# Second block of input rows loaded first, query weights centred earlier, feed-forward maxima and squares by chunk

## The chip, the cores and the metric

The kernel runs on one NeuronCore of a Trainium2 chip. The core has five engines that run on their own and meet at semaphores: TensorE (PE; matmuls, and transpositions as matmuls against an identity), VectorE (DVE), ScalarE (ACT), GpSimd (POOL) and SyncE (SP, which here only issues DMAs). ScalarE issues some DMAs too. The metric is the device time of one execution in microseconds; of several runs the median counts.

## The reference

Input are 32 batches of 100 rows of 512 numbers (x) and 32 contexts of 361 rows of 256 numbers. The last 16 context rows of each batch (called DCA) have weights of their own. Cut to what matters:

```python
# cross attention, 16 heads of 32 numbers
k_dca = ln(y_dca @ Wkd + bkd);  v_dca = y_dca @ Wvd + bvd
q = ln(layernorm(x) @ Wq + bq)              # ln: per head, with weight and bias
k = ln(y_main @ Wk + bk);       v = y_main @ Wv + bv
x = x + (attn(q, k, v) + attn(q, k_dca, v_dca)) @ Wo + bo

# feed-forward with quantised activations and ternary weights
def bitlinear(x, w):
    xn = x * rsqrt(mean(x * x) + 1e-6)
    scale = 127 / max(abs(xn))
    return (round(xn * scale) / scale) @ ternary(w).T
z = silu(bitlinear(layernorm(x), w1)) * bitlinear(layernorm(x), w2)   # 1408 wide
x = x + bitlinear(z, w3)
```

So each hidden row z needs two numbers before it can be quantised: its largest absolute value and its mean square, over 1408 columns.

## The kernel before

All engines run programs written out by hand. **Set-up** (first 105 us): the weights are loaded; the mean over each head's 32 columns is taken off the weights and biases of queries, keys and DCA keys (`centre`), so that the head's layernorm needs only a variance; from the query weights the mean over their rows is taken off as well (`flatten`, with column sums that TensorE makes in `sum_wq`). Weights and activations are then split into a high part, in a format that TensorE reads at full rate, and a low part, the rest: `high_w` on ScalarE, `low_w` on VectorE; the products are made of three matmuls each. The DCA keys and values of all batches are projected, normalised, turned (`turn_dca`), stored to memory and later loaded by batch.

**Attention** is a software pipeline over batches. Each engine has a `body(b)` (L825 on PE, L1185 on ACT, L1587 on DVE, L554 on POOL, L443 on SP) in which the pieces of several batches stand interleaved: the keys of batch b+2 are projected, the queries of b+1, the scores of b. The set-up's own pieces hang in the bodies of b = -3, -2, -1 and 0 under `if at(b, k)`. A key chunk goes: projection (L642, PE), bias (L1478, DVE), square (L1112, ACT), variance (L1483, DVE), inverse root (L504, POOL), normalising (L1490, DVE), turning (L726, PE), scale and bias (L1125, ACT), high part (L1500, DVE), low part (L501, POOL). An input tile of 125 rows is loaded (L398), turned (L691), split (L1101, L1450) and projected; its Xb buffers are four.

Order is set by each engine's program alone: an engine that waits holds all that stands behind it. SP's queue before the loop is: weights, first context block and first rows, more weights, second context block (waits until the first has been split), stores of DCA values and keys, loads of them for batch 0, and only then the second block of rows and the third of context rows.

**Feed-forward** (from about 1050 us): 25 tiles of 128 rows. For tile t the gate and up products are made in chunks of 512, 512 and 384 columns (L960); ScalarE makes the gate's silu (L1329), VectorE the product with up (`hidden`, L1773) into WS. Then VectorE takes the largest value (`z_max`, L1780), ScalarE the mean square (`square_z`, L1310), VectorE and POOL the factors (L1726 to L1737, L603), ScalarE quantises (`round_z`, L1317), TensorE turns the result (L973) and multiplies it with the third weights (L984) while the next tile's products run. Beside it the tile after next is normalised (L1754), squared (`square_t`, L1299) and its maximum taken (L1758).

Of the kernel before, what the change touches and what calls it, by code (L numbers as in the profile page):

```python
# [60 lines left out]
def build(nc, x, yT, ydT, wq, wk, wv, wkd, wvd, wo, bq, bk, bv, bkd, bvd, bo,  # L61
# [5 lines left out]
    with ExitStack() as ctx:  # L67
# [13 lines left out]
        def pair(name, shape, stack):  # L81
# [97 lines left out]
        fs = sb("fs", [P, 4, 2, 14])  # L179

# [19 lines left out]
        dk_done, dk_biased, dk_squared, dk_sum, dk_var, dk_log, dk_rstd, dk_normed = (  # L200
            sem("dk_" + n) for n in ("done", "biased", "squared", "sum", "var", "log", "rstd", "normed"))
# [33 lines left out]
        z_squared, z_largest, h_turned, h_ready, y_done, out_ready = (  # L235
            sem(n) for n in ("z_squared", "z_largest", "h_turned", "h_ready",
# [149 lines left out]
        def _(sp):  # L386
# [52 lines left out]
            load_x((0, 1))  # L439
            load_y((0, 2))  # L440
# [193 lines left out]
        def _(pe):  # L634
# [190 lines left out]
            def body(b):  # L825
# [33 lines left out]
                if query(next2):  # L859
                    freed((live(next2), k_biased, CH * num(next2) + 1))  # L860
                    turn_x(tile(next2), B)
                if live(prev):
                    context(prev, 3)
                if live(next2):
                    freed((live(prev), d_copied, num(prev) + 1), (live(next1), kt_full, CH * num(next1) + 2))
                    project_k(next2, 1, A)
                    if at(b, -2):
                        for t in (2, 3):
                            project_dca_k(t)
                        project_dca_v(0)  # L870
                        sum_wq()
# [147 lines left out]
        def _(act):  # L1019
# [48 lines left out]
            def rsqrt_dca():  # L1068
                act.wait_ge(dk_var, DT)
                act.activation(dlog[:, :, :], dvar[:, :, :], ACT.Ln).then_inc(dk_log, 1)  # L1070
                act.wait_ge(dk_log, 1)
# [8 lines left out]
            def affine_dca(t):  # L1080
                if t == 0:
                    act.wait_ge(norm_loaded, 16 * 5)
# [102 lines left out]
            def body(b):  # L1185
# [696 lines left out]
```

## Time and profile before

| | |
|---|---|
| median of 3 runs | 1310.24 us (1309.41 to 1313.18) |
| the profiled execution | 1306.65 us |
| its span, first to last instruction | 1304.8 us |
| mean granted TensorE clock | 0.946 |
| PE busy | 1165.5 us (89%) |
| DVE busy | 972.7 us (75%) |
| ACT busy | 932.7 us (71%) |
| POOL busy | 737.6 us (57%) |

The profile's strip of 40 equal slices (32.6 us each; a digit is the busy share in tenths) shows the three stages for TensorE: `5538888999999999999999999999877659999997`. The first three digits are the set-up, the long run of 9 is attention, the dip to 5 is the change-over to the feed-forward, the last nines are the feed-forward. A busy share is an average over stages with different limits; what one change is worth is read in its own stage, from the wait that ends last there.

### The profile page before, as it was taken

To read this page: it belongs to the slowest core of one execution; us is meant where nothing else is said; L and a number is where in the kernel's file an instruction comes from. 1 tells how busy PE (TensorE), PEld (TensorE's weight loads), DVE (VectorE), ACT (ScalarE), POOL (GpSimd) and SP (SyncE) were. 2 spreads that over 40 slices of the span, in tenths; PEclk is the share of its full clock that TensorE was granted. 3 is DMA by queue.
4 is the path that set the end of the run, shared out by engine and by line. 5 is a ranking of instruction groups with operands and counts; after the bars stand their busy time and mean duration, and the time that the engine had idled before them with its cause. 6 is when DMAs were issued, how large, how long until landed. Compare 5 with 4: busy or idle time off the path is not lost.

```text
span 1304.8 us, 30302 instructions
## 1 busy us (share of the span) xinstructions
PE 1165.5 (89%) x10276; PEld 836.4 (64%) x10276; DVE 972.7 (75%) x1929; ACT 932.7 (71%) x2246; POOL 737.6 (57%) x518
## 2 busy tenths in 40 slices
PE   5538888999999999999999999999877659999997
PEld 2326666777777777777777777777655425555554
DVE  5727756888988897789888888888764257777774
ACT  1326878777877777778777887788888447777775
POOL 2337655778777786678777877777731022222221
PEclk8769979999999999999999999999987579999999
DMA  6022343111111111111121111211133011111110
GB/s 208 32 85 75 84 140 95 38 34 32 38 32 32 40 33 37 34 31 26 36 49 33 24 32 33 51 24 24 45 94 106 23 53 61 54 57 56 50 55 33
DMA packets 76270, 69.29 MB, mean 53 GB/s; under 512 B 47704, under 2 KB 55896, under 8 KB 76120
## 3 DMA queue, kind: packets, MB, share of 16 engines
q1 hardware_dynamic: 71608, 49.02, 13.8%
q10 hardware_dynamic: 4512, 18.36, 4.5%
q8 instruction: 84, 1.38, 0.5%
q14 instruction: 66, 0.54, 0.1%
HBM read 51.09 MB, written 16.25 MB: 52 GB/s over the span
## 4 chain that ended last, share of the span: by engine, by line
PE 64%; ACT 15%; issue 7%; DVE 6%; POOL 5%; DMA 2%; ACTq 1%; SPq 0%; DVEq 0%; POOLq 0%
PE PJ L642 27%; PE PT L779 9%; PE Z L769 5%; PE CTX L794 5%; ACT Pb L1143 3%; PE Z L960 3%; ACT ZQ L1317 3%; ACT Zsq L1310 3%; PE CTX L812 2%; PE PJ L726 2%; PE PJ L984 2%; PE PT L973 2%; POOL kr L504 2%; ACT PTs L1157 1%; ACT Tsq L1299 1%
## 5 line engine op out<-in xcount | busy, mean ns | idle before, releaser
L504 POOL TENSOR_TENSOR kr<-kvar,half 128x16 f32<-128x16 f32 (+1 forms) x96 | 314.0, 3271 | 81.8 <-DVE kvar L1485 74.3
L1143 ACT ACTIVATE Pb<-Z,nmax 100x345 f32<-100x345 f32 x512 | 277.7, 556 | 20.6 <-DVE SD L1513 15.8
L1518 DVE TENSOR_REDUCE nmax<-Z 100x2 f32<-100x690 f32 x256 | 220.0, 869 | 42.4 <-PE Z L769 42.4
L1157 ACT ACTIVATE PTs<-PT 128x400 f32<-128x400 f32 (+1 forms) x384 | 193.7, 504 | 75.8 <-PE PT L779 72.3
L779 PE MATMUL PT<-ident,Pb 100*128 100x100 f32 (+1 forms) x1536 | 211.0, 261 | 33.1 <-ACT PTs L1157 32.5
L779 PEld LDWEIGHTS PT<-ident,Pb 100*128 100x128 f32 (+1 forms) x1536 | 168.0, 151 | 87.0 <-issue 52.0
L960 PE MATMUL Z<-W,XQT 128*128 128x512 fp8e4 (+1 forms) x600 | 128.7, 365 | 1.6 <-issue 0.8
L1143 ACT ACTIVATION_READ_ACCUMULATOR Pb<-Z,nmax 100x1 f32 x512 | 109.2, 213 | 0.0
L504 POOL TENSOR_TENSOR qr<-qvar,half 125x16 f32<-125x16 f32 x26 | 78.5, 3018 | 46.6 <-DVE qvar L1467 46.6
L501 POOL TENSOR_TENSOR KT0low<-KF,KT0high 128x512 fp32r<-128x512 f32 (+1 forms) x48 | 57.9, 1206 | 71.0 <-DVE KT0high L1500 71.0
L960 PEld LDWEIGHTS Z<-W,XQT 128*128 128x128 bf16 x600 | 58.9, 98 | 60.5 <-issue 4.9
L794 PE MATMUL CTX<-PTs,V 128*32 128x100 f32 (+1 forms) x3072 | 96.8, 261 | 0.3 <-ACT PTs L1157 0.3
L501 POOL TENSOR_TENSOR KT1low<-KF,KT1high 128x512 fp32r<-128x512 f32 (+1 forms) x48 | 58.8, 1225 | 62.9 <-DVE KT1high L1500 62.9
L794 PEld LDWEIGHTS CTX<-PTs,V 128*32 128x32 f32 (+1 forms) x3072 | 67.3, 113 | 24.6 <-issue 18.8
L603 POOL TENSOR_TENSOR fs<-fs,ones_half 128x2 f32<-128x2 f32 (+1 forms) x27 | 18.4, 680 | 111.5 <-DVE fs L1726 111.5
L1773 DVE SCALAR_TENSOR_TENSOR WS<-Z,fs,SG 128x512 f32<-128x512 f32 (+1 forms) x75 | 52.8, 704 | 35.3 <-ACT SG L1329 30.4
L1478 DVE TENSOR_TENSOR Kb<-PJ,Bk 128x512 f32<-128x512 f32 (+1 forms) x96 | 65.6, 684 | 17.9 <-PE PJ L642 8.2
L504 POOL TENSOR_TENSOR fs<-fs,half 128x1 f32<-128x1 f32 (+1 forms) x52 | 32.0, 615 | 78.4 <-DVE fs L1749 78.4
L1125 ACT ACTIVATE KF<-PJ,norm 128x512 f32<-128x512 f32 (+1 forms) x96 | 71.9, 749 | 0.9 <-ACT RW L1039 0.9
L1483 DVE TENSOR_REDUCE kvar<-Ksq 128x16 f32<-128x512 f32 (+1 forms) x96 | 65.0, 677 | 5.7 <-ACT Ksq L1112 5.6
L984 PE MATMUL PJ<-W,HQT 128*128 128x512 fp8e4 x275 | 68.7, 384 | 0.3 <-ACT HQT L1338 0.3
L1112 ACT ACTIVATE Ksq<-Kb 128x512 f32<-128x512 f32 (+1 forms) x96 | 60.0, 625 | 11.4 <-DVE Kb L1478 10.9
(216 smaller groups left out, 2988.0 us busy)
## 6 DMA issues: line engine op xcount, KB each, us to landing
Yf<-yT SPq DMA_DIRECT2D x32, 361.0 KB, 3.5
XC<-x_scratch SPq DMA_DIRECT2D x25, 256.0 KB, 2.8
out<-OUT SPq DMA_DIRECT2D x25, 256.0 KB, 2.0
Xb<-x SPq DMA_DIRECT2D x25, 250.0 KB
x_scratch<-X SPq DMA_DIRECT2D x25, 250.0 KB
RW<-w1r ACTq DMA_DIRECT2D x8, 704.0 KB, 4.2
RW<-w2r ACTq DMA_DIRECT2D x8, 704.0 KB, 4.1
RW<-w3r ACTq DMA_DIRECT2D x8, 704.0 KB, 4.1
```

The costliest lines, as they stand in the source:

```text
L501: pool.tensor_tensor(dst, full, high.bitcast(F32), ALU.subtract).then_inc(ready, 1)
L504: pool.tensor_tensor(dst, src, half[0:rows, 0:n], ALU.pow).then_inc(ready, 1)
L642: mm = pe.matmul(out_, l, r, start=n == 0, stop=n == len(terms) - 1)
L779: mm = pe.transpose(PT[0:ROWS[c], j * S1:j * S1 + S1], Pb[0:S1, g % 2, j, c * P:c * P + ROWS[c]], ident[0:S1, 0:S1])
L794: mm = pe.matmul(CTX[HD * j:HD * j + HD, g * S1:g * S1 + S1], V[b[1] % 2][0:K, c, HD * h:HD * h + HD], PTs[CH * (g % 2) + c][0:K, j * S1:j ...
L960: mm = pe.matmul(bank_[:, 0:NCOL[n]], XQT[t[1] % 2][:, c * P:c * P + P], W12[w][:, c * HID + NOFF[n]:c * HID + NOFF[n] + NCOL[n]], start=c ...
L984: mm = pe.matmul(YB[:, :], HQT[:, k * P:k * P + P], W3[:, k * QD:k * QD + QD], start=k == 0, stop=k == HC - 1)
L1125: act.activation(KF[(b[1] + c) % 2][:, :, 0:R], src, ACT.Identity, bias=KB_, scale=KW).then_inc(kt_full, 1)
L1143: act.activation(Pb[0:S1, g % 2, j, :], S[j][0:S1, 0:MAIN], ACT.Exp, bias=nmax[:, h:h + 1], accum_out=rsum[b[1] % 2][:, h:h + 1]).then_inc ...
L1157: act.activation(PTs[CH * (g % 2) + c][0:ROWS[c], :], PT[0:ROWS[c], 0:GROUP * S1], ACT.Copy).then_inc(pt_copied, 1)
L1478: dve.tensor_tensor(Kb[c][0:R, :], bk_[0:R, :], Bk[0:R, :], ALU.add).then_inc(k_biased, 1)
L1518: dve.tensor_reduce(nmax[:, h:h + 2], Z[0:S1, 2 * i:2 * i + 2, 0:MAIN], X, ALU.max, negate=True).then_inc(s_max, 1)
```

## The change

**Loads.** SP issues the second block of input rows right behind the weights and the third block of context rows in front of the DCA key stores. ScalarE's queue issues the key bias (Bk) with the first small loads, under their semaphore.

**Query weights.** TensorE sums their columns behind the turning of the first rows. VectorE flattens and centres them right behind the first normalised key chunk; the low half follows one stage earlier, as do those of the value weights. ScalarE takes the high halves of the value and output weights in the same early body, before the query weights'. The centring of the query bias moves to between two pairs of DCA keys, the spreading of the value bias to behind the first query bias.

**Feed-forward.** `z_max` becomes one reduction for each chunk of 512, 512 and 384 columns and one over the three results; `square_z` becomes three, with a sum over three results on VectorE.

```diff
@@ SP: before the loop
             load_w(wof, wo, wo_loaded)
+            load_x((0, 1))
             load_y((0, 1))
             sp.wait_ge(dv_copied, DT)
             sp.dma_start(vd_dram..., VD[:, :, :]).then_inc(d_stored, 16)
+            load_y((0, 2))
...
             load_dca((0, 0))
-            load_x((0, 1))
-            load_y((0, 2))
@@ PE: body
+                    if at(b, -2):                 # behind project_k(next2, 0, B)
+                        for t in (2, 3):
+                            project_dca_k(t)
...
+                    if at(b, -2):                 # behind turn_x(tile(next2), B)
+                        sum_wq()
...
                     if at(b, -2):                 # behind project_k(next2, 1, A)
-                        for t in (2, 3):
-                            project_dca_k(t)
                         project_dca_v(0)
-                        sum_wq()
...
-                        turn_dca(0)
-                        turn_dca(1)
                         for t in (1, 2, 3):
                             project_dca_v(t)
-                        turn_dca(2)
-                        turn_dca(3)
+                        for t in range(DT):
+                            turn_dca(t)
@@ ACT: loads and body
+            load_bias(Bk, bk, norm_loaded)
             act.wait_ge(wk_loaded, 16)
-            for dst, src in ((Bk, bk), (Bq, bq), (Bo, bo)):
+            for dst, src in ((Bq, bq), (Bo, bo)):
...
-                        high_w(Wq, wqf, wq_centred, 2, wq_high)
-                        high_w(Wv, wvf, wv_loaded, 16, wv_high)
...
                         square_dca(1)
+                        high_w(Wv, wvf, wv_loaded, 16, wv_high)
                 if query(next1):
                     high_x(tile(next1), A)
+                    if at(b, -1):
+                        high_w(Wo, wof, wo_loaded, 16, wo_high)
...
                         square_dca(2)
+                        high_w(Wq, wqf, wq_centred, 2, wq_high)
                         square_dca(3)
@@ ACT: feed-forward
-            def square_z(t):
+            def square_z(t, n):
                 k = t[1] % 4
-                act.wait_ge(z_done, 3 * tnum(t) + 3)
-                act.activation(Zsq, WS[:, k % 2, :], ACT.Square, scale=HID ** -0.5, accum_out=z_factor(t, SQUARES)).then_inc(z_squared, 1)
+                act.wait_ge(z_done, 3 * tnum(t) + n + 1)
+                r = slice(NOFF[n], NOFF[n] + NCOL[n])
+                act.activation(Zsq[:, r], WS[:, k % 2, r], ACT.Square, scale=HID ** -0.5, accum_out=zsum[:, k % 2, n:n + 1]).then_inc(z_squared, 1)
...
+                square_z(t, 0)
                 swish(t, 2)
+                square_z(t, 1)
                 if projects:
                     h_copy(prev, 2)
                 if prepares:
                     square_t(n)
-                square_z(t)
+                square_z(t, 2)
@@ DVE: feed-forward
+                    dve.wait_ge(z_squared, 3 * tnum(z) + 3)
+                    dve.tensor_reduce(z_factor(z, SQUARES), zsum[:, z[1] % 2, :], X, ALU.add).then_inc(z_summed, 1)
+                    dve.wait_ge(z_summed, tnum(z) + 1)
...
+                z_max(t, 0)
                 hidden(t, 1)
...
+                z_max(t, 1)
                 hidden(t, 2)
                 if prepares:
                     t_norm(n)
-                z_max(t)
+                z_max(t, 2)
                 if prepares:
                     t_max(n)
+                z_max_all(t)
```

Three places in the programs, as they come. VectorE in the set-up, from the first normalised key chunk on (Kb a chunk of keys, kr its inverse roots; wqf the query weights; dvar, dr and DK the variances, roots and normalised keys of the DCA rows; cmean scratch). Before:

```order
L1490 TENSOR_TENSOR Kb<-Kb,kr 128x512
L1403 TENSOR_REDUCE dvar<-VD 128x16
L1405 TENSOR_SCALAR dvar<-dvar 128x16
L1483 TENSOR_REDUCE kvar<-Ksq 128x16
L1485 TENSOR_SCALAR kvar<-kvar 128x16
L1403 TENSOR_REDUCE dvar<-VD 128x16
L1405 TENSOR_SCALAR dvar<-dvar 128x16
L1390 SCALAR_TENSOR_TENSOR wqf<-PT,wqf 128x2048
L1432 BN_STATS xstat<-Xb 125x6
```

VectorE at the same place now:

```order
L1495 TENSOR_TENSOR Kb<-Kb,kr 128x512
L1395 SCALAR_TENSOR_TENSOR wqf<-PT,wqf 128x2048
L1383 TENSOR_REDUCE cmean<-wqf 128x64
L1384 TENSOR_SCALAR cmean<-cmean 128x64
L1385 TENSOR_TENSOR wqf<-wqf,cmean 128x2048
L1488 TENSOR_REDUCE kvar<-Ksq 128x16
L1490 TENSOR_SCALAR kvar<-kvar 128x16
L1408 TENSOR_REDUCE dvar<-VD 128x16
L1410 TENSOR_SCALAR dvar<-dvar 128x16
L1400 TENSOR_TENSOR Wqlow<-wqf,Wqhigh 128x2048
L1408 TENSOR_REDUCE dvar<-VD 128x16
L1410 TENSOR_SCALAR dvar<-dvar 128x16
```

The flattening, the centring (which stood ten rows further down, behind the normalised DCA keys) and the low half of the query weights now stand in front of the last two variances of the DCA keys.

SP's queue from the output weights on (Yf the context rows, Xb the input rows, VB the DCA values of a batch). Before:

```order
L388 DMA wof<-wo 128x4x512
L402 DMA Yf<-yT 128x2x361
L433 DMA vd_scratch<-VD 128x4x512
L436 DMA kd_scratch<-KDThigh 128x4x512
L436 DMA kd_scratch<-KDTlow 128x4x512
L415 DMA VB<-vd_scratch 16x2x32 x8
L398 DMA Xb<-x 125x512
L402 DMA Yf<-yT 128x2x361
```

And now:

```order
L389 DMA wof<-wo 128x4x512
L399 DMA Xb<-x 125x512
L403 DMA Yf<-yT 128x2x361
L435 DMA vd_scratch<-VD 128x4x512
L403 DMA Yf<-yT 128x2x361
L439 DMA kd_scratch<-KDThigh 128x4x512
L439 DMA kd_scratch<-KDTlow 128x4x512
L416 DMA VB<-vd_scratch 16x2x32 x8
```

The second block of rows has moved past both stores and the eight value loads, the third block of context rows past the key stores.

ScalarE in the feed-forward, from one quantisation on (ZQ the quantised hidden row, SG the gate, XQT and HQT turned inputs, Tsq and Zsq squares). Before:

```order
L1317 ACTIVATE ZQ<-WS,fs 128x1408
L1329 ACTIVATE SG<-Z,fs 128x512
L1305 ACTIVATE XQT<-PJ 128x512
L1338 ACTIVATE HQT<-PT 128x512
L1338 ACTIVATE HQT<-CTX 128x512
L1329 ACTIVATE SG<-Z,fs 128x384
L1338 ACTIVATE HQT<-PT 128x384
L1299 ACTIVATE Tsq,fs<-TN 128x512
L1310 ACTIVATE Zsq,fs<-WS 128x1408
```

And now:

```order
L1320 ACTIVATE ZQ<-WS,fs 128x1408
L1332 ACTIVATE SG<-Z,fs 128x512
L1307 ACTIVATE XQT<-PJ 128x512
L1341 ACTIVATE HQT<-PT 128x512
L1341 ACTIVATE HQT<-CTX 128x512
L1313 ACTIVATE Zsq,zsum<-WS 128x512
L1332 ACTIVATE SG<-Z,fs 128x384
L1313 ACTIVATE Zsq,zsum<-WS 128x512
L1341 ACTIVATE HQT<-PT 128x384
L1301 ACTIVATE Tsq,fs<-TN 128x512
L1313 ACTIVATE Zsq,zsum<-WS 128x384
```

The one square over 1408 columns at the end of a tile's work has become three, of which two stand in front of the last gate and the last copy.

## Rows read from the trace of the kernel before

**Rows 1.** Windows: start:end, length, busy time of each engine (instructions), granted clock, DMA.

```profile
500.00:900.00 400.00, 393.99 (x4060) 305.12 (x4059) 335.70 (x675) 311.32 (x854) 306.19 (x168) 1.00 0.14 34
1098.00:1136.00 38.00, 36.64 (x204) 20.12 (x202) 29.73 (x62) 28.60 (x49) 9.63 (x22) 1.00 0.18 56
```

**Rows 2.** Waits, 0 to 135 us: total, times, longest.

```profile
PE PJ L691 <- DMA Xb<-x: 21.2, 1, 21.2
...
PE PJ L642 <- DVE Wqlow L1395: 12.6, 1, 12.6
```

**Rows 3.** The chain that ended last: start, duration, what.

```profile
62.29 5.47 PE PJ L642 x12
...
70.21 4.42 POOL qr L504
...
86.39 4.88 DMA Xb<-x
...
91.41 1.06 PE PJ L691 x4
```

**Rows 4.** Timeline, VectorE in the set-up: start, duration, operation, idle time before.

```profile
20.49 0.69 DVE L1378 TENSOR_REDUCE cmean<-Bk 128x16 f32<-128x512 f32 x1 [4.13 <-DMA bvT<-bvd]
...
32.36 0.69 DVE L1490 TENSOR_TENSOR Kb<-Kb,kr 128x512 f32<-128x512 f32 x1 [0.43 <-POOL kr L504]
...
35.61 2.29 DVE L1390 SCALAR_TENSOR_TENSOR wqf<-PT,wqf 128x2048 f32<-128x2048 f32 x1 [0.16 <-PE PT L684]
...
41.47 2.28 DVE L1378 TENSOR_REDUCE cmean<-wqf 128x64 f32<-128x2048 f32 x1
...
44.01 2.29 DVE L1380 TENSOR_TENSOR wqf<-wqf,cmean 128x2048 f32<-128x2048 f32 x1
...
71.77 0.68 DVE L1478 TENSOR_TENSOR Kb<-PJ,Bk 128x512 f32<-128x512 f32 x1
...
101.85 2.29 DVE L1395 TENSOR_TENSOR Wolow<-wof,Wohigh 128x2048 fp32r<-128x2048 f32 x1
```

**Rows 5.** Timeline, the other engines in the set-up.

```profile
48.65 1.04 PE L670 MATMUL Z<-ident,DK 128*128 128x128 f32 x8
...
49.34 1.90 ACT L1061 ACTIVATE Wqhigh<-wqf 128x2048 fp32r<-128x2048 f32 x1
...
53.70 2.91 POOL L504 TENSOR_TENSOR kr<-kvar,half 89x16 f32<-89x16 f32 x1 [5.05 <-DVE kvar L1485]
...
56.58 2.48 POOL L501 TENSOR_TENSOR KDTlow<-Yd,KDThigh 128x512 fp32r<-128x512 f32 x2
...
62.67 1.73 POOL L501 TENSOR_TENSOR Y1low<-Yf,Y1high 128x722 fp32r<-128x722 f32 x1 [3.61 <-DVE Y1high L1445]
...
68.59 0.50 PE L642 MATMUL PJ<-Wkhigh,Y1high 128*128 128x512 f32 x1 [0.17 <-DVE Qb L1459]
...
95.53 3.28 POOL L504 TENSOR_TENSOR kr<-kvar,half 128x16 f32<-128x16 f32 x1
```

**Rows 6.** The quantisation's line: count, shortest/median/longest in ns, first and last start.

```profile
L1317 ACT ACTIVATE ZQ<-WS,fs x25: 1468/1470/1471, 1070.0 to 1294.3; 128x1408 f32<-128x1408 f32 x25
```

**Rows 7.** Groups by line and shape, 980 to 1305 us: count | busy us, mean ns | idle before.

```profile
L1780 DVE TENSOR_REDUCE fs<-WS 128x1 f32<-128x1408 f32 x25 | 40.3, 1612 | 0.1
...
L1310 ACT ACTIVATE Zsq<-WS 128x1408 f32<-128x1408 f32 x25 | 34.1, 1366 | 0.0
...
L1758 DVE TENSOR_REDUCE fs<-TN 128x1 f32<-128x512 f32 x25 | 16.9, 676 | 0.1
...
L1299 ACT ACTIVATE Tsq<-TN 128x512 f32<-128x512 f32 x25 | 15.6, 622 | 18.7 <-DVE TN L1754 18.7
L1773 DVE SCALAR_TENSOR_TENSOR WS<-Z,fs,SG 128x384 f32<-128x384 f32 x25 | 15.4, 618 | 22.2 <-ACT SG L1329 18.7 <-PE Z L960 3.6
```

**Rows 8.** Timeline, one feed-forward tile.

```profile
1131.07 0.54 DVE L1754 TENSOR_SCALAR TN<-XC,fmv,fs 128x512 f32<-128x512 f32 x1
...
1131.99 0.62 ACT L1299 ACTIVATE Tsq<-TN 128x512 f32<-128x512 f32 x1
```

More of the change, by code:

```diff
@@ L179, in build @@
         fs = sb("fs", [P, 4, 2, 14])
+        zmax, zsum = (sb(n, [P, 2, 3]) for n in ("zmax", "zsum"))
         Z = ctx.enter_context(nc.psum_tensor("Z", [P, GROUP, 512], F32))
@@ L199, in build @@
             sem(n) for n in ("f_abs", "f_sum", "f_step", "f_rounded", "f_clipped", "f_quant"))
-        dk_done, dk_biased, dk_squared, dk_sum, dk_var, dk_log, dk_rstd, dk_normed = (
-            sem("dk_" + n) for n in ("done", "biased", "squared", "sum", "var", "log", "rstd", "normed"))
+        dk_done, dk_biased, dk_squared, dk_sum, dk_var, dk_rstd, dk_normed = (
+            sem("dk_" + n) for n in ("done", "biased", "squared", "sum", "var", "rstd", "normed"))
         dkt_done, dkt_high, dkt_low, dv_done, dv_copied, d_stored = (
@@ L234, in build @@
         gate_done, up_done, swish_done, z_done = (sem(n) for n in ("gate_done", "up_done", "swish_done", "z_done"))
-        z_squared, z_largest, h_turned, h_ready, y_done, out_ready = (
-            sem(n) for n in ("z_squared", "z_largest", "h_turned", "h_ready",
+        z_squared, z_summed, z_largest, h_turned, h_ready, y_done, out_ready = (
+            sem(n) for n in ("z_squared", "z_summed", "z_largest", "h_turned", "h_ready",
                              "y_done", "out_ready"))
@@ L1069, in rsqrt_dca @@
                 act.wait_ge(dk_var, DT)
-                act.activation(dlog[:, :, :], dvar[:, :, :], ACT.Ln).then_inc(dk_log, 1)
-                act.wait_ge(dk_log, 1)
+                act.activation(dlog[:, :, :], dvar[:, :, :], ACT.Ln).then_inc(dk_rstd, 1)
+                act.wait_ge(dk_rstd, 1)
                 act.activation(dr[:, :, :], dlog[:, :, :], ACT.Exp, scale=-0.5).then_inc(dk_rstd, 1)
@@ L1081, in affine_dca @@
                 if t == 0:
-                    act.wait_ge(norm_loaded, 16 * 5)
+                    act.wait_ge(norm_loaded, 16 * 6)
                     act.wait_ge(dv_done, DT)
@@ L1274, in body @@
                         square_dca(2)
+                        high_w(Wq, wqf, wq_centred, 2, wq_high)
                         square_dca(3)
+                        copy_dca_v(0)
                         rsqrt_dca()
-                        copy_dca_v(0)
                 if live(prev2):
@@ L1409, in refine_dca @@
                 d = cmean[:, 0:DT * H].rearrange("p (t h) -> p t h", h=H)
-                dve.wait_ge(dk_rstd, 1)
+                dve.wait_ge(dk_rstd, 2)
                 then(dve.tensor_tensor(d, dr[:, :, :], dr[:, :, :], ALU.mult))
@@ L1594, in body @@
                     var_k(next1, 2)
-                    if at(b, -1):
-                        centre_bias(Bq, 3)
-                        spread_bias_v()
                     norm_k(next1, 1)
                     if at(b, -1):
-                        low_w(Wq, wqf, wq_high, q_ready)
+                        low_w(Wv, wvf, wv_high, v_ready)
                 if live(next2):
@@ L1604, in body @@
                         low_w(Wk, wkf, wk_high, k_ready)
-                        dve.wait_ge(bias_loaded, 16 * 5)
+                        dve.wait_ge(norm_loaded, 16 * 6)
                         centre_bias(Bk, 1)
@@ L1615, in body @@
                     bias_q(tile(next1), B)
+                    if at(b, -1):
+                        spread_bias_v()
                 if live(prev):
@@ L1628, in body @@
                     if at(b, -2):
-                        dve.wait_ge(norm_loaded, 16 * 5)
                         centre_bias(Bkd, 2)
@@ L1668, in body @@
                     if at(b, -2):
-                        var_dca(2)
+                        flatten(wqf[:, :, :])
+                        centre(wqf[:, :, :], QC, wq_centred, 2)
                     var_k(next2, 1)
                     if at(b, -2):
+                        var_dca(2)
+                        low_w(Wq, wqf, wq_high, q_ready)
                         var_dca(3)
-                        dve.wait_ge(wq_loaded, 16)
-                        flatten(wqf[:, :, :])
                     if at(b, -1):
@@ L1698, in body @@
                         norm_dca(1)
-                        centre(wqf[:, :, :], QC, wq_centred, 2)
+                        dve.wait_ge(bias_loaded, 16 * 4)
+                        centre_bias(Bq, 3)
                         norm_dca(2)
@@ L1724, in means @@
                         dve.wait_ge(t_squared, tnum(e) + 1)
-                    dve.wait_ge(z_squared, tnum(e) - 1)
+                    z = shift(e, -2)
+                    dve.wait_ge(z_squared, 3 * tnum(z) + 3)
+                    dve.tensor_reduce(z_factor(z, SQUARES), zsum[:, z[1] % 2, :], X, ALU.add).then_inc(z_summed, 1)
+                    dve.wait_ge(z_summed, tnum(z) + 1)
                 dve.tensor_scalar(factor(e, MEAN), factor(e, SQUARES), RMS_EPS, None, ALU.add).then_inc(mean_done, 1)
@@ L1775, in hidden, with z_max, z_max_all @@
                                          op0=ALU.mult, op1=ALU.mult).then_inc(z_done, 1)
-            def z_max(t):
-                T, k = tnum(t), t[1] % 4
-                dve.wait_ge(z_done, 3 * T + 3)
-                dve.tensor_reduce(z_factor(t, LARGEST), WS[:, k % 2, :], X, ALU.max, apply_absolute_value=True).then_inc(z_largest, 1)
+            def z_max(t, n):
+                T, k = tnum(t), t[1] % 2
+                dve.wait_ge(z_done, 3 * T + n + 1)
+                dve.tensor_reduce(zmax[:, k, n:n + 1], WS[:, k, NOFF[n]:NOFF[n] + NCOL[n]], X, ALU.max, apply_absolute_value=True).then_inc(z_largest, 1)
+            def z_max_all(t):
+                T, k = tnum(t), t[1] % 2
+                dve.wait_ge(z_largest, 4 * T + 3)
+                dve.tensor_reduce(z_factor(t, LARGEST), zmax[:, k, :], X, ALU.max).then_inc(z_largest, 1)
             def finish(t):
@@ L1806, in tbody @@
                 if projects:
-                    dve.wait_ge(z_largest, tnum(t))
+                    dve.wait_ge(z_largest, 4 * tnum(t))
                 if not final(t):
@@ L1831, in _ @@
             last = (0, NT - 1)
-            dve.wait_ge(z_largest, NT)
+            dve.wait_ge(z_largest, 4 * NT)
             factors((0, NT + 1))
```

4 lines of the change are left out of this document (removed).

## The prediction

> **What bounds the kernel now.** I read the windows by stage first. From 500 to 900 us TensorE is busy for 393.99 of 400 us at a granted clock of 1.00, the upper of its two levels (2.4 GHz) [rows 1]. The change touches nothing there, so what it is worth lies in the set-up (the first 105 us) and in the feed-forward (from about 1050 us). In four tiles of the latter (1098 to 1136 us) TensorE is busy for 36.64 of 38.00 us [rows 1]: 0.34 us a tile is idle, and that is the most that a change which leaves TensorE's own work alone can give there.
>
> Second, the waits of the first 135 us. Two on TensorE stand out: 21.2 us in which the turning of the second block of input rows (PJ L691) waits for its DMA, and 12.6 us in which the first query projection (PJ L642) waits for the low half of the query weights [rows 2]. Third, the chain of waits, to see whether they lie on the path: they do. The projection runs from 62.29, the rows' DMA is issued at 86.39 and takes 4.88, the turning starts at 91.41 [rows 3]. So late an issue is SP's order: the load stands behind the stores of the DCA keys and the eight value loads.
>
> **The change, set-up.** I walk the new order with the durations of the old rows.
>
> *Key bias.* VectorE idles for 4.13 us until 20.49, until the last of five small loads has landed [rows 4]. The bias of the keys now comes with an earlier group, so this wait goes. ScalarE, however, now splits the value weights before the input rows: half the width of the 1.90 us row [rows 5], 1.0 us. Some 3 us are left, and the first normalised key chunk moves from 32.36 to 29.4 [rows 4]. The earlier bias load travels beside the first weights. What that costs them no row shows; between nothing and all of the 4.13, and I take nothing, since VectorE works on other weights until 16 us and that is the nearest cover.
>
> *Query weights.* Flattening and centring now follow that chunk at once: 0.69 for the chunk, then 2.29 + 2.28 + 2.29 with a small step of 0.26 between the last two (41.47 + 2.28 to 44.01) [rows 4]: done at 37.2 instead of 46.3. ScalarE's high half takes 1.90 [rows 5] (39.1), the low half as long as that of the output weights, same shape, 2.29 [rows 4]: 41.4. The projection's own input is ready 20 us sooner.
>
> *What is late next.* The DCA keys. Their last variance stood before the flattening at 35.61 [rows 4]; now it stands behind the low half, at 42.3 (41.4, and 0.9 for a pass over 512 columns and a small step). In the old order 14.1 us pass from there until TensorE has turned the last of them (48.65 + 1.04 [rows 5]); 4.8 of these were VectorE centring the query weights (41.47 to 46.30 [rows 4]), which is gone, and centring the query bias comes in with 1.6 (two passes over 512 columns, 0.69 each, and a small step). 42.3 + 14.1 - 4.8 + 1.6 = 53.2 is a late end, as TensorE waited for copies within the 14.1; I take 52. The turnings stand in front of the projection on TensorE, so it starts at 52, not 62.29: 10 us. It takes 5.47 [rows 3], and the biased queries are there at 58.2.
>
> *GpSimd's queue.* Before the keys of block 1 can be projected, GpSimd needs one inverse root (2.91), two low halves of DCA keys (2.48) and that of the block's context rows (1.73) [rows 5], together 7.1. The root started at 53.70 [rows 5]. Two weight splits on ScalarE (2.9 us) are gone from in front of it, but the copies before them end 2.3 later, as the turnings do: 53.1, and 60.2 with the 7.1. That is later than 58.2 and decides: the keys of block 1 start at 60.2, not 68.59 [rows 5], 8.4 us sooner. Their first chunk takes six matmuls, at most half of the twelve in 5.47, and 0.68 for the bias [rows 4]: the rows of block 1 are turned from 63.6, not 91.41.
>
> *What holds later.* GpSimd again: the low half of a key chunk (as a DCA half, 1.24), the query root (2.91 to 4.42 [rows 3, 5]), two DCA halves (2.48), another key chunk (1.24), the next key root (3.28 [rows 5]): from 60.2 to 71.4 or 72.9, where it was 98.8 (95.53 + 3.28). From there to the end of the low half of the output weights (101.85 + 2.29 = 104.1 [rows 4]) 5.3 us passed; now at most 1.9 less, since the high half of the output weights no longer stands in ScalarE's way there. So 74.8 to 78.2 instead of 104.1: 26 to 29 us. I take 27. Bounds: if only the late load goes, the turning could follow the bias at 71.77 + 0.68 [rows 4], 19.0 sooner; more than both waits, 33.8 [rows 2], it can't be.
>
> *Moved past queues.* SP issues the second block's rows while it would have waited for the context buffer, so it delays nothing. The load of the third context block now stands in front of the key stores and waits for GpSimd's 60.2; those stores wait for halves that come later, so nothing is held. What waits for "output weights ready" (SP's rows of block 2, GpSimd's constants) moves with it. The merged semaphore of the DCA root moves no instruction. Behind the set-up all engines hold the old order, so the 27 us stay.
>
> **The change, feed-forward.** Quantisation starts 25 times from 1070.0 to 1294.3 us, 9.35 a tile [rows 6]. The loop that sets this: quantisation, turning, copies, square of the normalised rows (Tsq), square of the hidden row (Zsq), factors.
>
> Squares: one pass over 1408 columns, 1.37 us, becomes 512 + 512 + 384. By the rows at 512 (0.62) and 1408 (1.37) [rows 7] a column costs 0.83 ns and an instruction 0.20, so 384 take 0.52. At the end of a tile's work stands 0.52 instead of 1.37: 0.85 less. Against it: the first chunk (0.62) stands before the last gate activation, VectorE's last product starts 0.62 later, and with it the normalisation. That has slack: it ends at 1131.61 and its square starts at 1131.99 [rows 8], so 0.3 of the 0.62 arrives. The second chunk fills ScalarE's idle time before the last copy. VectorE then sums three numbers and waits for itself, 0.2, as the small step between two passes [rows 4]. Net: 0.85 - 0.3 - 0.2 = 0.35 a tile.
>
> Maxima: 1.61 becomes 0.68 + 0.68 + 0.54 by the same fit of the rows at 512 and 1408 [rows 7], and 0.2 for the three. The first two lie in VectorE's idle time, 22.2 us in 25 tiles before the last product alone [rows 7], longer now. If that cover were gone they would cost 0.5 a tile.
>
> That is just what TensorE has idle (0.34), so three engines would be near their limits at once, and I take 0.27: 6.5 us for 24 tiles. Bounds: 8.2 gained (24 x 0.34), and 9.4 lost, were all that ScalarE has to do more (2 x 0.62 + 0.52 against 1.37, 0.39 a tile) to come on the path.
>
> **Sum.** The profiled run took 1306.65, of which 1304.8 is its span; 27 + 6.5 off gives 1273.2. The median of the runs, 1310.24, lies 3.6 above the profiled one; from it, 1276.7, and I forecast 1277.
>
> **Rivals.**
> 1. *GpSimd gives back set-up time.* VectorE now does its heavy two-input passes (low halves, normalising) beside the roots on GpSimd. For it: a root takes 4.42 where another takes 2.91 [rows 3, 5]. Were all three roots on my path 1.5 longer and the low halves queued likewise, some 6 us go: 1283. Against it: the long passes end at 41.4, before the path enters GpSimd's queue. The Trainium skill (SBUF — State Buffer, Who interferes with whom) says that a VectorE operation with two inputs in SBUF and a GpSimd operation that reads SBUF exclude each other for a whole instruction, whichever came first. By that rule the 4.42 is a block and not chance, which speaks for this rival; the trace agrees in that row.
> 2. *The query weights come sooner for nothing.* The DCA keys, pushed back behind them, end last at about 62. Then only the load counts: 19 + 6.5, 1285. For it: 53.2 is already close, and each copy of DCA values waits for ScalarE. Against it: 9 us lie between.
> 3. *The feed-forward gains nothing.* Chunks cost more at ScalarE's hand-overs than the last one saves: 1283. For it: the slack is 0.38 a tile. Against it: the fit of rows 7.
> 4. *Slower.* ScalarE works in order, with two chunks in front of the last gate activation and the last copy, for which TensorE waits. If each piece held it as long as the whole pass does, it would be 2 x 0.75 + 0.85 = 2.35 above my price; less the 0.35 gained, a tile takes 2.0 longer than now: 24 x 2.0 = 48 lost against 27 gained, 1331. It decides from 1.1 a tile (27 / 24) on. Against it: 0.62 for 512 columns [rows 7].
>
> **How the numbers follow.** Forecast 57 in 100 (1270 to 1281), rival 1 14, rival 2 10, rival 3 14, rival 4 3; 2 for a mixture that comes out within 0.3% of before. 0.3% is 3.9 us, about what a measurement of this kernel tells from no change. Faster 0.95, same 0.02, slower 0.03. Range 1268 (42 off: 33.8 and 8.2) to 1290 (20 off: 19 and 1); the loss of 9.4 beside a set-up that gains 19 alone (1301) would need rivals 2 and 4 at once, and stays outside.
>
> **What would show it.** Right: no TensorE wait for the DMA of the rows; the first query projection at 50 to 54 with the turning of the DCA keys in front of it; block 1's keys released by GpSimd at about 60; the low half of the output weights done at 75 to 78; quantisation every 9.0 to 9.15 us with TensorE idle below 0.1 a tile. Wrong: a projection still waiting for the query weights, roots on GpSimd above 4 us throughout, or a longer ScalarE wait before quantisation.

## The result and the profile after

The changed kernel takes 1272.31 us (median of 4 runs, 1269.98 to 1274.34) against 1310.89 for the kernel before (4 runs): a ratio of 0.9705, interval 0.9687 to 0.9722. That is 38.6 us less; the forecast was 1277, 33.2 below the 1310.24 of its time. The profiled execution took 1274.34 with a span of 1272.5, 2.0 above its median; that of before lay 4.2 below its own, so that the two spans differ by only 32.3. Line numbers of the changed kernel are higher by 1 to 14.

**The set-up.** The chain of waits from 35 to 80 us (start, duration, what) answers to [rows 3]:

```profile
39.38 2.29 DVE Wqlow L1400
...
52.99 4.87 POOL kr L505
57.85 2.45 POOL KDTlow L502 x2
60.30 1.68 POOL Y1low L502
...
62.11 2.92 PE PJ L643 x6
...
65.80 1.11 PE PJ L692 x4
...
70.63 3.29 POOL kr L505
...
75.44 2.21 DVE Wolow L1400
```

The DMA of the second block of rows is gone from the chain. GpSimd's queue stands on it three times in a row, with the root of the third key chunk, two low halves of DCA keys and that of the context rows, as the walk through the queue had it, and once more with the next key root. The waits of the first 110 us (total, times, longest) answer to [rows 2]:

```profile
PE PJ L643 <- POOL Y1low L502: 6.7, 1, 6.7
...
PE PJ L643 <- POOL Y0low L502: 1.9, 1, 1.9
```

Neither the 21.2 us for the rows nor the 12.6 for the query weights is left. In their place TensorE waits 6.7 us for GpSimd's low half of the context rows. The prediction's times stand so beside the trace:

| | before | forecast | after |
|---|---|---|---|
| first normalised key chunk starts | 32.36 | 29.4 | 29.63 |
| query weights centred | 46.30 | 37.2 | 37.40 |
| their low half done | 62.14 | 41.4 | 41.67 |
| query projection starts | 62.29 | 52 | 51.97 |
| projection of block 1's keys starts | 68.59 | 60.2 | 62.11 |
| rows of block 1 turned from | 91.41 | 63.6 | 65.80 |
| next key root ends | 98.81 | 71.4 to 72.9 | 73.91 |
| low half of the output weights done | 104.14 | 74.8 to 78.2 | 77.64 |

The rows behind it, VectorE and the others, answer to [rows 4, 5]:

```profile
29.63 0.69 DVE L1495 TENSOR_TENSOR Kb<-Kb,kr 128x512 f32<-128x512 f32 x1 [0.43 <-POOL kr L505]
30.24 2.28 DVE L1395 SCALAR_TENSOR_TENSOR wqf<-PT,wqf 128x2048 f32<-128x2048 f32 x1
...
35.11 2.29 DVE L1385 TENSOR_TENSOR wqf<-wqf,cmean 128x2048 f32<-128x2048 f32 x1
...
39.38 2.29 DVE L1400 TENSOR_TENSOR Wqlow<-wqf,Wqhigh 128x2048 fp32r<-128x2048 f32 x1 [0.25 <-ACT Wqhigh L1063]
...
75.35 2.29 DVE L1400 TENSOR_TENSOR Wolow<-wof,Wohigh 128x2048 fp32r<-128x2048 f32 x1
```

```profile
51.97 0.48 PE L643 MATMUL PJ<-Wqhigh,XNThigh 128*125 128x512 f32 x1
...
52.99 4.87 POOL L505 TENSOR_TENSOR kr<-kvar,half 89x16 f32<-89x16 f32 x1 [0.47 <-DVE kvar L1490]
...
63.60 2.90 POOL L505 TENSOR_TENSOR qr<-qvar,half 125x16 f32<-125x16 f32 x1
```

**The feed-forward.** The windows of the 24 tiles from the first quantisation to the last, of the changed kernel (start:end, length, busy time of PE, PEld, DVE, ACT and POOL, granted clock, DMA):

```profile
1047.30:1261.80 214.50, 211.72 (x1180) 119.36 (x1180) 180.15 (x445) 178.75 (x379) 54.73 (x119) 1.00 0.16 53
```

and of the kernel before:

```profile
1070.00:1294.30 224.30, 214.07 (x1180) 117.65 (x1180) 171.85 (x349) 168.14 (x282) 54.59 (x119) 1.00 0.16 51
```

A tile takes 8.94 us (214.5 / 24) instead of 9.35: 0.41 less, 9.8 in all. TensorE's idle time falls from 0.43 to 0.12 a tile, while VectorE and ScalarE do more. What is gone is TensorE's wait for the quantised rows, here of the kernel before:

```profile
PE PT L973 <- ACT ZQ L1317: 7.6, 23, 0.4
```

In the changed kernel it is 0.3 us in all. The idle time gives 7.4 of the 9.8 us; the other 2.4 are busy time, which the trace counts lower for the same 1180 matmuls (211.72 instead of 214.07), and why is not shown. The quantisation's line of the changed kernel, which answers to [rows 6], and what ScalarE waits for in these 24 tiles:

```profile
L1320 ACT ACTIVATE ZQ<-WS,fs x25: 1458/1470/1477, 1047.3 to 1261.8; 128x1408 f32<-128x1408 f32 x25
```

```profile
ACT ZQ L1320 <- DVE fs L1743: 19.3, 24, 1.8
...
ACT SG L1332 <- PE Z L961: 14.0, 23, 1.4
```

```profile
ACT SG L1329 <- PE Z L960: 0.5, 1, 0.5
```

ScalarE now waits 0.6 us a tile for TensorE's products, where before it waited 0.5 us in all (the last row is of before), and its wait for the factors in front of the quantisation falls from 26.7 to 19.3: TensorE, busy for 211.72 of 214.50 us, has little left to give.

**Where the rest is.** 26.5 in the set-up and 9.8 in the feed-forward make 36.3, but the spans differ by 32.3. Between the last root of the input rows (951.81, now 925.84) and the first quantisation (1070.0, now 1047.3) the profiled execution needs 121.5 us instead of 118.2. In that stretch the granted clock drops to 0.50, the lower of the two levels (1.2 GHz), for spells whose number and place differ between kernels with the same instructions there: the profiled executions of all kernels of this document need 118.1 to 121.5 for it. I take these 3.3 us for spread of single executions, since the medians (38.6) don't show them; no run was made for them, nor for the 2.3 by which the medians differ more than the 36.3 of the two stages.

### The profile page after: what moved, and what is told of

Read it like the earlier page. It is cut to its first block, busy times and chain, and to the rows that moved or that the text cites. A ratio compares the mean times of both kernels' runs of the same rounds, so it can differ in the third digit from the quotient of the medians.

```text
span 1272.5 us, 30554 instructions
## 1 busy us (share of the span) xinstructions
PE 1166.7 (92%) x10276; PEld 839.0 (66%) x10276; DVE 983.8 (77%) x2029; ACT 943.6 (74%) x2346; POOL 739.6 (58%) x518
## 4 chain that ended last, share of the span: by engine, by line
PE 74%; ACT 9%; POOL 5%; issue 5%; DVE 5%; DMA 1%; ACTq 1%; SPq 0%; DVEq 0%; POOLq 0%
PE PJ L643 27%; PE PT L780 10%; PE Z L961 9%; PE Z L770 5%; PE CTX L795 5%; PE PJ L985 5%; ACT Pb L1145 3%; POOL kr L505 3%; PE CTX L813 2%; PE PJ L727 2%; PE PT L974 2%; ACT PTs L1159 1%; ACT RW L1041 1%; PE PJ L692 1%; ACT W L1055 1%
## 5 line engine op out<-in xcount | busy, mean ns | idle before, releaser
L780 PE MATMUL PT<-ident,Pb 100*128 100x100 f32 (+1 forms) x1536 | 211.8, 262 | 33.5 <-ACT PTs L1159 33.2
L1136 ACT ACTIVATE V<-PJ 128x512 f32<-128x512 f32 (+1 forms) x96 | 57.6, 600 | 13.5 <-PE PJ L643 12.6
```

The lines of the kernel that those rows point to most:

```text
L780: mm = pe.transpose(PT[0:ROWS[c], j * S1:j * S1 + S1], Pb[0:S1, g % 2, j, c * P:c * P + ROWS[c]], ident[0:S1, 0:S1])
```

## The experiments

Four kernels divide the change. `setup_only` takes the feed-forward of before into the changed kernel, `ffn_only` the chunks into the kernel before (with the merged semaphore of the DCA root, which moves no instruction). `load_only` has of the whole change only the early load:

```diff
             load_w(wof, wo, wo_loaded)
+            load_x((0, 1))
             load_y((0, 1))
...
+            load_y((0, 2))
...
             load_dca((0, 0))
-            load_x((0, 1))
-            load_y((0, 2))
```

and `late_load` undoes this edit alone in the changed kernel. What was expected:

> The changed kernel with the feed-forward of before (one maximum and one square over 1408 columns). Theory (set-up and feed-forward are worth what the two traces show, and add up): the low half of the output weights ends near 77.6 us as in the changed kernel, instead of 104.1; quantisation every 9.35 us again; 26.5 to 27 us off the 1310.9 of before, 1284. Rival (part of the set-up gain is only seen in the trace and is given back in attention): 1290 or more.

> The kernel before with the chunked maxima and squares alone. Theory (a tile takes 8.94 instead of 9.35 us, 24 times 0.41): 9.8 off, 1301. The prediction's own term: 6.5 off, 1304. Rival (the shorter tile of the changed kernel is owed to something else than the chunks, the set-up cannot reach it): no gain, 1311.

> The kernel before with the early load of the second block of input rows (and the third block of context rows in front of the key stores) alone. Theory (load and query weights each hold a part): turning of the second block at 72.5 instead of 91.4, with the query projection still at 62.3; the next inverse root of keys ends about 81.6, the low half of the output weights about 87: 17 to 19 off, 1292 to 1294. Rival (the query weights come sooner for nothing, the load is all): 27 off, 1284.

> The changed kernel with the second block of input rows and the third of context rows loaded behind the DCA stores and loads, as before. Theory: the last low half of the DCA keys ends at 69 as in the changed kernel, the load is issued 9.3 us later (as before, 77.1 to 86.4) at 78.3 and the turning starts at 83.3: 8 us of the set-up remain, with the feed-forward's 9.8: 1293. Rival (the load is hidden anyway, the reordered weights make the gain): 1273.

| | median us | before, same chip | ratio, interval |
|---|---|---|---|
| setup_only | 1281.05 | 1309.53 | 0.9786, 0.9773 to 0.9800 |
| ffn_only | 1300.02 | 1309.53 | 0.9930, 0.9917 to 0.9944 |
| load_only | 1290.89 | 1309.53 | 0.9867, 0.9848 to 0.9885 |
| late_load | 1287.81 | 1309.53 | 0.9840, 0.9821 to 0.9860 |

Set-up (28.5, where 26.5 to 27 were expected) and feed-forward (9.5 for 9.8) add up to 38.0, about the whole 38.6. The rival that attention gives something back falls. The load alone is worth 18.6, within the 17 to 19 expected; the reordered weights alone 21.7 less the feed-forward's 9.5, that is 12.2, where 8 were expected. Why they give so much with the load still late is in `late_load`'s trace: the low halves of the DCA keys, for which the stores in front of the load wait on SP, are done 9.8 us sooner, and the turning of the rows follows:

```profile
64.78 2.48 POOL L502 TENSOR_TENSOR KDTlow<-Yd,KDThigh 128x512 fp32r<-128x512 f32 x2
...
81.50 1.06 PE L692 MATMUL PJ<-ident,Xb 125*128 125x125 f32 x4 [18.18 <-DMA Xb<-x]
```

They end at 67.26, and at 77.07 in the kernel before; the turning starts at 81.50 instead of 91.41. I had taken their end from the changed kernel (69). The earlier turning makes 9.9 of the 12.2; the stretch from the turning to the end of the low half of the output weights (92.62, in the kernel before 104.14) is 1.6 shorter too. The wait for the DMA, still 18.2 us, says by itself little of what ends it.

**Which chunks make the feed-forward's gain.** Both kernels are the one before with one half of the edit (`squares_only` again with the merged semaphore):

```diff
 maxima_only
+                z_max(t, 0)
                 hidden(t, 1)
+                z_max(t, 1)
                 hidden(t, 2)
-                z_max(t)
+                z_max(t, 2)
+                z_max_all(t)
 squares_only
+                square_z(t, 0)
                 swish(t, 2)
+                square_z(t, 1)
-                square_z(t)
+                square_z(t, 2)
```

> The kernel before with the maximum in chunks and the square in one piece. Theory (the square on ScalarE ends last: VectorE waits 0.43 us a tile for it, and the chunks only lengthen that wait): quantisation every 9.3 to 9.4 us as before, VectorE's wait for the square about 1.3 a tile, 1309.5 within 2.5. Rival (the maximum is what ends last, the chunks of squares are there for the ride): most of the 9.5 that both gain, 1300 to 1302.

> The kernel before with the square in chunks and the maximum in one piece. Theory (two chains end side by side: the last product starts 0.6 later behind the first chunk, and the whole maximum of 1.61 and that of the normalised rows stand behind it on VectorE, which now ends last, at 1134.75 instead of 1134.17 in the tile shown): 0.3 to 0.6 a tile lost, 1317 to 1324. The prediction's working taken for the squares alone (0.35 a tile gained, the maxima nothing): 1301. Rival (no change, each chain has slack for the other): 1309.5.

`maxima_only` takes 1309.95 (before 1309.41; ratio 1.0002, interval 0.9991 to 1.0012): nothing. `squares_only` takes 1314.17, slower (1.0036, 1.0023 to 1.0049). Together they gain 9.5. In the kernel before, VectorE waits at the end of a tile for the square:

```profile
1134.17 0.17 DVE L1726 TENSOR_SCALAR fs<-fs 128x2 f32<-128x2 f32 x1 [0.43 <-ACT Zsq L1310]
```

The same place in `maxima_only`:

```profile
1133.53 0.55 DVE L1781 TENSOR_REDUCE zmax<-WS 128x1 f32<-128x384 f32 x1
1133.99 0.67 DVE L1759 TENSOR_REDUCE fs<-TN 128x1 f32<-128x512 f32 x1
1134.58 0.15 DVE L1786 TENSOR_REDUCE fs<-zmax 128x1 f32<-128x3 f32 x1
1136.17 0.17 DVE L1727 TENSOR_SCALAR fs<-fs 128x2 f32<-128x2 f32 x1 [1.44 <-ACT Zsq L1311]
```

and of `squares_only`, with ScalarE's last square beside it:

```profile
1125.89 1.61 DVE L1787 TENSOR_REDUCE fs<-WS 128x1 f32<-128x1408 f32 x1
1127.42 0.68 DVE L1765 TENSOR_REDUCE fs<-TN 128x1 f32<-128x512 f32 x1
1128.01 0.15 DVE L1731 TENSOR_REDUCE fs<-zsum 128x1 f32<-128x3 f32 x1
```

```profile
1126.64 0.51 ACT L1312 ACTIVATE Zsq<-WS 128x384 f32<-128x384 f32 x1
```

In the first, VectorE is through sooner and waits 1.44 us for the square, which is where it was. In the second the square is done at 1127.15 and VectorE, without a gap, is still at the maxima until 1128.0: the other chain ends last. Two chains on two engines ended 0.4 us apart, and only shortening both shortens the tile. The loss of `squares_only` (4.8 us, 0.2 a tile; 0.3 to 0.6 expected) is the first chunk in front of the last gate, which puts off the last product: it starts 4.69 us after the quantisation instead of 4.08.

**The bias and GpSimd's queue.** `late_bias` undoes the early load of the key bias. Three kernels try to shorten the path that is left, by moving a low half on VectorE or GpSimd in the changed kernel:

```diff
 late_bias (ScalarE's loads)
-            load_bias(Bk, bk, norm_loaded)
-            for dst, src in ((Bq, bq), (Bo, bo)):
+            for dst, src in ((Bk, bk), (Bq, bq), (Bo, bo)):
 wo_early (VectorE)
                     norm_k(next1, 2)
+                    if at(b, -1):
+                        low_w(Wo, wof, wo_high, o_ready)
...
-                        low_w(Wo, wof, wo_high, o_ready)
 wv_gap (VectorE)
                     norm_k(next1, 1)
-                    if at(b, -1):
-                        low_w(Wv, wvf, wv_high, v_ready)
...
                         centre_bias(Bq, 3)
+                        low_w(Wv, wvf, wv_high, v_ready)
 kdt_late (GpSimd)
                     q_norm(tile(next1))
-                    if at(b, -1):
-                        low_dca(2)
-                        low_dca(3)
...
                     k_norm(next2, 0)
+                    if at(b, -1):
+                        low_dca(2)
+                        low_dca(3)
```

> The changed kernel with the key bias loaded with the later small loads, as before. Theory: centring it starts at 20.5 instead of 16.4, the first key bias at 22.1 instead of 18.5; VectorE is dense from there to 41.7, so all that follows is 2.7 to 3.6 later, the low half of the output weights at 80.3 to 81.2: 1275 to 1276. Rival (GpSimd's queue and the waits between 42 and 66 take it up): 1272.

> The changed kernel with the low half of the output weights moved up on VectorE, from 75.4 into its idle 62.6 to 65.05 us. Theory: the high half of the queries, the constants on GpSimd and the first scores come 2.3 us sooner: 1270. Rival (a two-input pass on VectorE and GpSimd's low half and root at the same time exclude each other, so GpSimd's queue, which is the path there, gets longer by up to 2.3): 1272, with the root after 63.6 at more than 2.9 or the low half before it at more than 1.71.

> The changed kernel with the low half of the value weights moved up on VectorE, from 53.4 us (beside GpSimd's inverse root of 4.87) into VectorE's idle 48.2 to 50.2, while GpSimd waits. Theory (the two-input pass is what lengthens the root, as in the run before where the low half of a key chunk took 3.91 instead of 1.71 beside the 2.28 of the output weights): the root takes 2.9 to 3.7, all behind it on GpSimd comes 1.2 to 2.0 sooner, low half of the output weights done at 75.6 to 76.4 instead of 77.6: 1270.5. Rival (other passes beside the root do it, or its time is its own): root 4.87 again, 1272.3.

> The changed kernel with the last two low halves of the DCA keys (2.51 us on GpSimd, 66.5 to 69.0) behind the inverse root of 70.63, in GpSimd's wait of 3.79 for the output weights. Theory (GpSimd's queue sets the end of the set-up): root at 68.1, low half of the output weights done at 75.1 instead of 77.6, 2.5 off: 1269.8. Rival (the DCA stores and the loads behind them on SP, 5 us later, hold the third block of rows): 1272 or more, with a wait of TensorE for the rows' DMA near 91.

> Both moves together. Theory: their gains add up, the low half of the output weights done at 73.4, 1268. Rival (one of the two only moves a wait): no better than the better one.

`late_bias` takes 1274.2 (0.9736 of before, 0.9723 to 0.9748), too close to the changed kernel (0.9705, 0.9687 to 0.9722) for more than a sign. Its trace is clearer: the first key bias starts at 22.00 instead of 18.46 and the low half of the output weights ends at 81.52 instead of 77.64. Nothing between takes the delay up, as the theory had it, with 3.9 us rather than 2.7 to 3.6.

`wo_early` gains nothing, 1275.3 (0.9735, 0.9722 to 0.9748). The trace shows what the rival named, and more. VectorE and GpSimd there:

```profile
61.30 3.91 POOL L502 TENSOR_TENSOR KT0low<-KF,KT0high 128x512 fp32r<-128x512 f32 x1
61.89 2.28 DVE L1400 TENSOR_TENSOR Wolow<-wof,Wohigh 128x2048 fp32r<-128x2048 f32 x1
```

GpSimd's low half took 1.71 us in the changed kernel and takes 3.91 beside VectorE's 2.28: the difference is 2.20. That VectorE was idle there was no cover, for its pass holds up the engine that is on the path: the key root ends at 75.49 instead of 73.91. The constants on GpSimd still come 2.3 sooner, as the theory had it, but the scores don't. The eight matmuls of the output bias on TensorE, which stand in front of the turning of the queries, start 1.9 later and take longer, first in the changed kernel, then in `wo_early`:

```profile
72.17 3.63 PE L679 MATMUL CTX<-wof,Bkd 128*128 128x512 f32 x8
```

```profile
74.03 6.35 PE L679 MATMUL CTX<-wof,Bkd 128*128 128x512 f32 x8
```

The granted clock is 1.00 over the first and 0.56 in the mean over the second (2.4 GHz, and mostly 1.2), so 2.7 of the 4.6 us by which the queries are turned late go with the clock of this one execution. How much of the missing gain is owed to GpSimd and how much to the clock, the medians don't separate.

`wv_gap` moves the pass the other way, off GpSimd's path. With the low half of the value weights in a place where GpSimd waits anyway, the root that took 4.87 takes less, and VectorE's last weights come sooner:

```profile
48.02 1.23 DVE L1400 TENSOR_TENSOR Wvlow<-wvf,Wvhigh 128x1024 fp32r<-128x1024 f32 x1
...
73.66 2.28 DVE L1400 TENSOR_TENSOR Wolow<-wof,Wohigh 128x2048 fp32r<-128x2048 f32 x1
```

```profile
52.18 3.73 POOL L505 TENSOR_TENSOR kr<-kvar,half 89x16 f32<-89x16 f32 x1 [0.46 <-DVE kvar L1490]
```

The low half of the output weights ends at 75.94, 1.7 sooner than in the changed kernel. Of this 0.8 is there before the root starts (52.18 instead of 52.99), and that is spread between executions, for `wo_early` and `kdt_late`, which change nothing ahead of it, start it at 52.36 and 52.65; 0.9 comes from the root on. The median is 1269.66 (0.9701, 0.9688 to 0.9714), the lowest of all, but its interval overlaps that of the changed kernel, so the gain is a sign in one trace and not shown as time. That the pass lengthens the root is shown (3.73 for 4.87). 0.8 of the root's excess over 2.91 is left.

`kdt_late` takes 1273.06 (0.9715, 0.9702 to 0.9729) and both moves together 1273.87 (0.9721, 0.9708 to 0.9735): my theory fell. The low half of the output weights ends at 78.06 and 77.81, where 75.1 and 73.4 were expected. The rival's reason fell as well, for from 60 to 140 us TensorE has no wait for a DMA in either. GpSimd, rid of 2.5 us of work, waits 2.14 of them for the high half of the key chunk, and the two moved pieces then run beside the normalising of the next chunk on VectorE:

```profile
68.31 1.19 POOL L502 TENSOR_TENSOR KT0low<-KF,KT0high 128x512 fp32r<-128x512 f32 x1 [2.14 <-DVE KT0high L1505]
69.61 3.45 POOL L505 TENSOR_TENSOR kr<-kvar,half 128x16 f32<-128x16 f32 x1
72.86 2.97 POOL L502 TENSOR_TENSOR KDTlow<-Yd,KDThigh 128x512 fp32r<-128x512 f32 x2
```

```profile
73.10 1.59 DVE L1495 TENSOR_TENSOR Kb<-Kb,kr 128x512 f32<-128x512 f32 x1
```

1.59 where the changed kernel shows 0.69. The chain through TensorE, ScalarE and VectorE to that high half was as long as GpSimd's queue, so the queue alone was not what set the end.

## Why the prediction was right

*Load and weights.* The step "only the load counts" as a floor (19) and both waits as a ceiling (33.8) held: 18.6 by itself, at the floor, and 28.5 with the weights. Rival 2 (the weights come for nothing) is refuted by 12.2 us in `late_load` and by the 9.8 between `load_only` and `setup_only`.

*The walk.* All eight times of the table came within 2.2 us. The largest step that was off is GpSimd's first root, taken at 2.91 and measured at 4.87; it accounts for the 1.9 that the keys of block 1 were late. That the end still fell into its range (77.64 in 74.8 to 78.2) is in part luck: the next key root ended 1.0 behind its range, and the stretch after it took 3.73, near the lower end of the 3.4 to 5.3 allowed. The 52 for the query projection was likewise a choice below the 53.2 that the sum gave. Rival 1 had priced this kind of thing at 6 us, with the argument against it that the long passes end before the path enters GpSimd's queue. That argument failed in part: the value weights' low half (1.22) stood beside the root, and `wv_gap` shows that it cost 1.14 of the 1.96. For the other 0.8 the trace has a reading (last section): 27 other roots of the changed kernel that start while VectorE normalises a key chunk take 3.72 or 3.73, as this one does in `wv_gap`; at its old place no such pass was running. The two later roots took 2.90 and 3.28, so the rival's 6 us did not come about. Its row of 4.42 was read rightly as a block in its length, but not in the order that the rival's rule names: that root had begun at 70.21, and the pass over the value weights that it gave way to only at 70.64.

*The query projection's 5.47.* That duration came from a stretch with the granted clock at 0.50. At its new place the twelve matmuls run from 51.97 to 54.99, at a granted clock of 1.00:

```profile
50.00:55.00 5.00, 4.58 (x27) 3.56 (x26) 4.72 (x10) 3.13 (x5) 2.68 (x2) 1.00 0.55 211
```

It changed nothing, as GpSimd decided what came behind; had the queries decided, the sum would by my estimate have been off by 2.4 (5.47 less 3.02). A matmul's duration is to be moved with the clock that it will meet, not only with its shape.

*The key bias.* Expected to bring some 3 us at the first key chunk, it brought 2.7 (32.36 to 29.63), and taking it back costs 3.9 at the end of the set-up.

*The feed-forward: right in sign, 6.5 for 9.8.* The size was wrong, and so were two of the signs named for it: a tile takes 8.94 us and not 9.0 to 9.15, and TensorE idles for 0.12 and not below 0.1. Two terms were mis-sized. The ceiling of 0.34 a tile was read from a window of four tiles that cuts them at odd places; over 24 tiles TensorE idles for 0.43. And 0.27 was taken as a share of it out of caution, though the sum of the edits was 0.35; measured is 0.41. The working also left out a condition: it priced the squares as the gain and the maxima as costing nothing. The squares alone lose; VectorE's chain of the two maxima was 0.43 us from being last in the tile of [rows 8], and the chunked maximum is what lets the square's gain through. Rival 3 (nothing gained) would have been right for either half alone. Rival 4 (chunks as long as the whole) is refuted by the lengths:

```profile
L1313 ACT ACTIVATE Zsq<-WS 128x512 f32<-128x512 f32 x48 | 31.1, 649 | 0.0
...
L1313 ACT ACTIVATE Zsq<-WS 128x384 f32<-128x384 f32 x24 | 12.2, 508 | 0.0
...
L1786 DVE TENSOR_REDUCE zmax<-WS 128x1 f32<-128x512 f32 x48 | 32.7, 681 | 0.9
...
L1786 DVE TENSOR_REDUCE zmax<-WS 128x1 f32<-128x384 f32 x24 | 13.1, 546 | 0.1
```

0.65, 0.51, 0.68 and 0.55 us, against 0.62, 0.52, 0.68 and 0.54 by the fit through [rows 7].

## What to carry to other kernels

Walk the new order with the old durations, engine by engine, and ask at each step which queue, not which wait, ends last: the two waits removed here held 33.8 us, and the 28.5 gained follow from GpSimd's queue and the chain of equal length beside it, which no large wait named. Where two chains on two engines end close together, an edit of one of them can measure as nothing or as a loss, and is still half of a gain. An idle stretch of VectorE is no free place for a two-input pass where GpSimd is about to start an operation of the path; inside a root that is already under way it cost nothing here.

## What the runs showed of the hardware

A pass of VectorE with two inputs in SBUF and an operation of GpSimd held each other up: 3.91 instead of 1.71 us on GpSimd beside a pass of 2.28; the root 3.73 instead of 4.87 when a pass of 1.22 is taken from beside it; 1.59 instead of 0.69 on VectorE beside GpSimd's low halves. The Trainium skill (SBUF — State Buffer, Who interferes with whom) states such an exclusion, for the whole instruction of whichever came first. The last of the three agrees with it: the first of GpSimd's two low halves ran from 72.86 to 74.13, VectorE's pass of 73.10 ended 0.56 behind it, and the second low half took 1.73 instead of 1.24. The first two don't quite. There VectorE's pass began behind GpSimd's operation (61.89 behind 61.30, 53.42 behind 52.99), ran its usual 2.28 and 1.22 us, and the earlier operation grew by about that. In both, VectorE was already normalising a key chunk when GpSimd's operation began, and the pass followed without a gap, here in the changed kernel:

```profile
52.82 0.68 DVE L1495 TENSOR_TENSOR Kb<-Kb,kr 128x512 f32<-128x512 f32 x1
```

That GpSimd was held from its start by the first pass and let the second go ahead too fits these times; no run isolated it.

For the roots the trace decides more. Of the 122 roots over 16 columns in the changed kernel, 65 began with no two-input pass of VectorE running and took 2.90 to 3.23 us; 57 began while one ran and took 3.27 to 4.87. Into 25 of the 65 such a pass came later. All these passes took their usual time, 20 of the roots 2.90 to 2.92 and five 3.23, for which I have no cause. One pass is the low half of the query weights (2.29 us at 39.38), inside this root:

```profile
38.41 2.92 POOL L505 TENSOR_TENSOR kr<-kvar,half 128x16 f32<-128x16 f32 x1 [8.81 <-DVE kvar L1490]
```

So a root under way did not hold such a pass for its whole instruction, as the rule would have it; what counted was what VectorE was doing when the root began. The kernel before shows the same (2.90 to 3.23, and 3.27 to 4.42).

I had not expected an operation over 16 columns with one input to suffer too. In the changed kernel one of VectorE takes 3.66 us, until GpSimd's low half of the context rows ends at 61.97:

```profile
58.34 3.66 DVE L1472 TENSOR_SCALAR qvar<-qvar 125x16 f32<-125x16 f32 x1
```

```profile
57.82 2.48 POOL L502 TENSOR_TENSOR KDTlow<-Yd,KDThigh 128x512 fp32r<-128x512 f32 x2
60.26 1.71 POOL L502 TENSOR_TENSOR Y1low<-Yf,Y1high 128x722 fp32r<-128x722 f32 x1
```

From 100 to 900 us the same line takes 0.175 in the mean of 22. That GpSimd's low halves hold it can be read from all 122 operations of this kind (the small step behind each variance, of keys and queries): 33 took 0.57 us or more, and each of these ended within 0.04 us of the end of a low half on GpSimd; the other 89 took 0.17 to 0.18, and none of them met a low half but in its last 0.13 us. A pair of the usual kind:

```profile
69.89 0.67 DVE L1490 TENSOR_SCALAR kvar<-kvar 128x16 f32<-128x16 f32 x1
```

```profile
69.34 1.19 POOL L502 TENSOR_TENSOR KT0low<-KF,KT0high 128x512 fp32r<-128x512 f32 x1 [0.37 <-DVE KT0high L1505]
```

Why the first waited for two low halves stays open: in `wv_gap` the same operation takes 0.53 and ends with the one low half that was under way.
